# Graph layers on one core: row statistics taken two slabs at a time, and three slabs per block scaled by VectorE instead of GpSimd in the first pass

**Profiler page.** The page is one execution under the profiler, slowest core; times in us unless marked ns, Lnnn a source line. Parts: engine busy times, 40 slices in busy tenths (PEclk is TensorE's granted clock), DMA queues, the critical chain, the costliest instruction groups (busy, mean ns, idle before and its releaser), DMA issues.

```text
span 2772.0 us, 53972 instructions
## 1 busy us (share of the span) xinstructions
PE 2097.7 (76%) x15433; PEld 1878.9 (68%) x15433; DVE 2290.8 (83%) x8235; ACT 2020.7 (73%) x5708; POOL 1612.2 (58%) x2619
## 2 busy tenths in 40 slices
PE   0210009989999985988888878894399999999988
PEld 0100008988889885877777778784288888887877
DVE  4889857888889865899999999989687887867665
ACT  0029975887889856677777776858499999896856
POOL 5016657777777762777646645440477766755440
PEclk9999999998999977989888887977699999997969
DMA  0049966888889865455555555543466666654542
GB/s 14 2 168 382 371 256 215 278 284 265 280 288 303 293 192 200 140 170 181 179 168 174 171 168 160 179 127 113 125 173 185 173 174 178 175 163 134 148 111 96
DMA packets 262164, 523.50 MB, mean 189 GB/s; under 512 B 101225, under 2 KB 102260, under 8 KB 261864
## 3 DMA queue, kind: packets, MB, share of 16 engines
q1 hardware_dynamic: 217325, 451.15, 47.6%
q0 software_dynamic: 43680, 68.58, 11.4%
q10 hardware_dynamic: 859, 0.23, 0.0%
HBM read 324.98 MB, written 194.81 MB: 188 GB/s over the span
## 4 chain that ended last, share of the span: by engine, by line
PE 42%; DVE 32%; ACT 12%; POOL 6%; issue 4%; DMA 3%; SPq 1%; DVEq 0%; ACTq 0%
PE ps L1250 20%; DVE hot_ L920 7%; ACT rows_f_ L1066 6%; POOL got_f_ L687 6%; PE ps L1285 6%; PE ps L1295 6%; PE ps L1235 5%; DVE stat_b_ L855 5%; DVE stat_a_ L855 5%; PE ps L1266 4%; DVE rows_f_ L993 3%; DVE hot_p_ L749 2%; DVE y_f_ L984 2%; DMA got_f_<-table,src_of 2%; DVE low_f_ L894 2%
## 5 line engine op out<-in xcount | busy, mean ns | idle before, releaser
L687 POOL DMA_INDIRECT got_f_<-table,src_of x1365 | 1453.2, 1065 | 833.3 <-issue 372.8
L1250 PE MATMUL ps<-hot_,high_f_ 128*96 128x304 f32 (+46 forms) x3750 | 1029.1, 309 | 189.9 <-DVE hot_ L920 185.9
L1250 PE MATMUL ps<-hot_,low_f_ 128*96 128x304 f32 (+46 forms) x3750 | 998.4, 304 | 0.0
L1250 PEld LDWEIGHTS ps<-hot_,high_f_ 128*96 128x96 f32 (+1 forms) x3750 | 693.4, 185 | 266.4 <-DVE low_f_ L894 109.8
L920 DVE TENSOR_SCALAR hot_<-node_at,dst_of 128x368 fp32r<-128x368 f32 (+33 forms) x1875 | 792.8, 462 | 42.7 <-PE ps L1250 40.9
L1250 PEld LDWEIGHTS ps<-hot_,low_f_ 128*96 128x96 f32 (+1 forms) x3750 | 695.5, 185 | 30.1
L1079 ACT COPY z_f_<-ps 97x1024 f32<-97x1024 f32 (+2 forms) x294 | 300.5, 1022 | 229.1 <-PE ps L1250 228.4
L1091 ACT ACTIVATE y_f_<-ps,ds 128x96 f32<-128x96 f32 x1568 | 388.0, 374 | 82.5 <-PE ps L1266 81.7
L1235 PE MATMUL ps<-ident_f,in_f_ 128*97 128x128 f32 (+1 forms) x1568 | 219.1, 286 | 267.0 <-DMA in_f_<-table 267.0
L855 DVE BATCH_NORM_STATS2 stat_a_<-y_f_ 128x6 f32<-128x96 f32 x1952 | 383.6, 244 | 2.9 <-ACT y_f_ L1091 2.9
L1235 PEld LDWEIGHTS ps<-ident_f,in_f_ 128*97 128x97 f32 (+1 forms) x1568 | 191.9, 176 | 267.3 <-DMA in_f_<-table 267.3
(11 more groups left out here) (117 smaller groups left out, 2620.0 us busy)
## 6 DMA issues: line engine op xcount, KB each, us to landing
x_f_<-in_x SPq DMA_DIRECT2D x146, 384.0 KB, 4.8
table<-rows_f_ SPq DMA_DIRECT2D x98, 396.0 KB
in_f_<-table SPq DMA_DIRECT2D x98, 396.0 KB
table<-rows_f_ SPq DMA_DIRECT2D x98, 392.0 KB
in_f_<-table SPq DMA_DIRECT2D x98, 392.0 KB
table<-rows_f_ SPq DMA_DIRECT2D x98, 388.0 KB
in_f_<-table SPq DMA_DIRECT2D x98, 388.0 KB
skip<-x_f_ SPq DMA_DIRECT2D x97, 384.0 KB, 3.7
```

Of the source, the lines that this page charges most:

```text
L687: pool.indirect_dma_start(out=got_f[g][:, u * w:(u + 1) * w], out_offset=None, in_=table[:, :], in_offset=bass.IndirectOffsetOnAxis(ap=src ...
L1250: last = pe.matmul(acc[0:w, h, :].rearrange("m (s p) -> m s p", p=P)[:, :, p0:p0 + pw], part[:, u * wide_w:u * wide_w + w], hot_view(slot, ...
```

**Starting point.**

| what | value |
|---|---|
| median of three runs | 2771.33 us |
| profiled execution, its own time | 2774.01 us |
| its span, first to last instruction | 2772.0 us |
| mean granted TensorE clock | 0.913 of full speed |
| busy: PE, DVE, ACT, POOL | 76%, 83%, 73%, 58% of the span |
| first pass | 182 to 403 us |
| layer 0, layer 1, last layer | 403 to 1085, 1085 to 1967, 1967 to 2772 us |

**Reference program.**

```
h = relu(layernorm(x))
for layer in 0, 1:                       # with self loops, norm = dis[src]*dis[dst]
    h = layernorm(tanh(segment_sum((h @ W)[src] * norm, dst) + b)) * g + be
x = x + h
h = relu(layernorm(x))
a = h + segment_sum(relu(h[src] + edge_attr), dst)
out = x + h + relu(relu(a @ W1 + b1) @ W2 + b2)
```

**Change tried.**

`moments` issues one `bn_stats` for two slabs: the input is read as 96 pairs, one number of slab s and then one of slab s+1, so that the even statistics are those of slab s and the odd ones those of slab s+1. Four instructions of 192 elements replace eight of 96, and the tile of statistics has three numbers a slab instead of six. `inverse_root` no longer joins halves: one instruction replaces five. The means are read where they lie, as every third number. `moments` waits, before it overwrites a statistics tile, for the instruction that read its means last. There are three ticks in `moments` instead of seven.

In the first pass the three `tensor_scalar` instructions per block move from GpSimd to VectorE, in place, for the block six behind the one whose statistics were just issued; GpSimd has nothing to do in this pass. Two ticks follow `moments` there and one follows the scaling.

```
-            def inverse_root(st, at, mean2_t, var_t, to, c):
+            def inverse_root(st, at, var_t, to, c):
                 dve.wait_ge(v_step, at)
-                dve.tensor_tensor(diff_f[:, 0:c], st[:, 0:c, 1], st[:, 0:c, 4], ALU.subtract).then_inc(v_step, 1)
-                at = step.up()
-                yield True
-                dve.tensor_tensor(mean2_t[:, 0:c], st[:, 0:c, 1], st[:, 0:c, 4], ALU.add)
-                yield True
-                dve.scalar_tensor_tensor(out=sum_f[:, 0:c], in0=st[:, 0:c, 2], scalar=EPS * D, in1=st[:, 0:c, 5],
-                                         op0=ALU.add, op1=ALU.add)
...
+                dve.tensor_scalar(var_t[:, 0:c], st[:, 0:c, 2], 1.0 / D, EPS, ALU.mult, ALU.add).then_inc(v_step, 1)

             def moments(st, i, tile):
-                for s in range(S):
-                    last = dve.bn_stats(st[:, i % 4 * S + s, :], tile[:, s, :])
-                    if s < S - 1:
+                if i % 4 == 0 and id(st) in mean_read:
+                    dve.wait_ge(*mean_read[id(st)])
+                for s in range(0, S, 2):
+                    c = i % 4 * S + s
+                    last = dve.bn_stats(st[:, c:c + 2, :].rearrange("p c k -> p (c k)"),
+                                        tile[:, s:s + 2, :].rearrange("p c d -> p d c"))
+                    if s < S - 2:
                         tick()
...
-                dve.scalar_tensor_tensor(out=shift_a[j][:, 0:c], in0=mean_a[j][:, 0:c], scalar=-0.5,
+                dve.scalar_tensor_tensor(out=shift_a[j][:, 0:c], in0=stat_a[j][:, 0:c, 1], scalar=-1.0,
                                          in1=scale_a[j][:, 0:c], op0=ALU.mult, op1=ALU.mult).then_inc(scales_done, 1)
+                mean_read[id(stat_a[j])] = scales_done, n + 1
+                spreads.up()
...
-        def fast_pool(pool):
-            for i in range(BLOCKS):
-                spread(pool, i)
+            def spread(i):
+                k, j = i % len(x0_f), i // 4 % 2
+                while waiting and spreads.n <= i // 4:
+                    tick()
+                dve.wait_ge(scales_done, i // 4 + 1)
+                for s in range(ROWS_P):
+                    c = i % 4 * S + s
+                    last = dve.tensor_scalar(x0_f[k][:, s, :], x0_f[k][:, s, :], scale_a[j][:, c:c + 1],
+                                             shift_a[j][:, c:c + 1], ALU.mult, ALU.add)
+                last.then_inc(spread_done, 1)
+                tick()

-            for i in range(BLOCKS):
-                at = moments(stat_a[n % 2], i, x0_f[k])
-                if at:
+            for i in range(BLOCKS + 6):
+                if i < BLOCKS:
+                    at = moments(stat_a[n % 2], i, x0_f[k])
+                    tick()
+                    tick()
+                if i >= 6:
+                    spread(i - 6)
+                if i < BLOCKS and at:
                     waiting.append(small0(n, at))
+                if i >= BLOCKS - 1:
+                    rest()
```

More of the change, by code:

```diff
@@ L307, in gnn_kernel @@
             x_f = sbs("x_f", X_RING, [P, S, D])
[L308 to L312, removed]
+            stat_a, stat_b = sbs("stat_a", 2, [P, COLS4, 3]), sbs("stat_b", 2, [P, COLS4, 3])
+            scale_a, shift_a, var_a, rstd_a, var_c = (
+                sbs(n, 2, [P, COLS4]) for n in ("scale_a", "shift_a", "var_a", "rstd_a", "var_c"))
+            neg_f, square_f, gap_f = (sb(n, [P, COLS4]) for n in ("neg_f", "square_f", "gap_f"))
             guess_f, power_f = sb("guess_f", [P, COLS4], i32), sbs("power_f", 3, [P, COLS4], i32)
@@ L690, in fast_pool @@
                         ).then_inc(quad_in[g], 16)
[L692 to L700, removed]
         def prologue_vector(dve):
@@ L851, in batch_free @@
                     dve.wait_ge(stored[n % 3], stored_before(stage, n))
+            mean_read = {}
             def moments(st, i, tile):
-                for s in range(S):
-                    last = dve.bn_stats(st[:, i % 4 * S + s, :], tile[:, s, :])
-                    if s < S - 1:
+                if i % 4 == 0 and id(st) in mean_read:
[5 more added lines that the diff above has]
+                    if s < S - 2:
                         tick()
@@ L867, in small0 @@
                     dve.wait_ge(applied, 4 * n - 4)
-                yield from inverse_root(stat_a[j], at, mean_a[j], var_a[j], rstd_a[j][:, 0:c], c)
+                yield from inverse_root(stat_a[j], at, var_a[j], rstd_a[j][:, 0:c], c)
                 dve.tensor_tensor(scale_a[j][:, 0:c], rstd_a[j][:, 0:c], ds2[:, cols, 0], ALU.mult).then_inc(v_step, 1)
@@ L877, in small0 @@
                 dve.tensor_copy(batch_rows(n, D + 1)[:, 0:c, D], ds2[:, cols, 1]).then_inc(cols_done, 1)
-            for i in range(BLOCKS):
-                k, n = i % len(x0_f), i // 4
-                dve.wait_ge(x0_in[k], 16 * (i // len(x0_f) + 1))
-                at = moments(stat_a[n % 2], i, x0_f[k])
-                if at:
+            spreads = Count()
+            def spread(i):
[11 more added lines that the diff above has]
+                if i < BLOCKS:
+                    k, n = i % len(x0_f), i // 4
+                    dve.wait_ge(x0_in[k], 16 * (i // len(x0_f) + 1))
+                    at = moments(stat_a[n % 2], i, x0_f[k])
[4 more added lines that the diff above has]
+                if i < BLOCKS and at:
                     waiting.append(small0(n, at))
+                if i >= BLOCKS - 1:
+                    rest()
             rest()
@@ L934, in small1 @@
                     dve.wait_ge(applied, (layer + 1) * BLOCKS)
-                yield from inverse_root(stat_a[j], at, mean_a[j], var_a[j], rstd_a[j][:, 0:c], c)
+                yield from inverse_root(stat_a[j], at, var_a[j], rstd_a[j][:, 0:c], c)
                 if layer == 1:
-                    dve.scalar_tensor_tensor(out=shift_a[j][:, 0:c], in0=mean_a[j][:, 0:c], scalar=-0.5,
+                    dve.scalar_tensor_tensor(out=shift_a[j][:, 0:c], in0=stat_a[j][:, 0:c, 1], scalar=-1.0,
                                              in1=rstd_a[j][:, 0:c], op0=ALU.mult, op1=ALU.mult).then_inc(scales_done, 1)
+                    mean_read[id(stat_a[j])] = scales_done, 2 * BATCHES + n + 1
                     return
@@ L944, in small1 @@
                 dve.wait_ge(scales_done, (layer + 1) * BATCHES + n + 1)
-                dve.scalar_tensor_tensor(out=batch_rows(n, D + 3)[:, 0:c, D], in0=mean_a[j][:, 0:c], scalar=0.5,
-                                         in1=scale_a[j][:, 0:c], op0=ALU.mult, op1=ALU.mult)
+                dve.scalar_tensor_tensor(out=batch_rows(n, D + 3)[:, 0:c, D], in0=stat_a[j][:, 0:c, 1], scalar=1.0,
+                                         in1=scale_a[j][:, 0:c], op0=ALU.mult, op1=ALU.mult).then_inc(v_step, 1)
+                mean_read[id(stat_a[j])] = v_step, step.up()
                 yield True
@@ L952, in small2 @@
                 rows_n = batch_rows(n, D + 2)
-                yield from inverse_root(stat_b[j], at, mean_b[j], var_c[j], rows_n[:, 0:c, D + 1], c)
-                dve.scalar_tensor_tensor(out=rows_n[:, 0:c, D], in0=mean_b[j][:, 0:c], scalar=-0.5,
+                yield from inverse_root(stat_b[j], at, var_c[j], rows_n[:, 0:c, D + 1], c)
+                dve.scalar_tensor_tensor(out=rows_n[:, 0:c, D], in0=stat_b[j][:, 0:c, 1], scalar=-1.0,
                                          in1=rows_n[:, 0:c, D + 1], op0=ALU.mult, op1=ALU.mult).then_inc(cols_done, 1)
+                mean_read[id(stat_b[j])] = cols_done, 2 * BATCHES + n + 1
             def shift_x(i):
```

**Estimate beforehand.** ScalarE was taken to bound the first pass, TensorE layer 0 and VectorE layer 1. Terms of +60, +8 and +65 us made +133 on 2774.0, median 2904; the forecast's own range was 2835 to 2985, the overall range 2725 to 2985.

**Outcome.** The kernel now needs 2.4% less time.

The changed kernel takes 2700.57 us (median of four runs, 2698.28 to 2715.57) against 2770.8 before: ratio 0.9762, 95% interval 0.9738 to 0.9785. It is 2.4% faster where 4.8% slower was forecast. The time lies in the bounds of the first rival, "alternation is free" (2716, 2690 to 2750).

The account below looks back on a forecast made before the run.

Parts of the forecast that it names:

- the first rival: Paired statistics: alternating reads cost nothing extra, a pair 0.26 us; first pass 0, layer 1 -50, time 2716; chance 0.20.
- What bounds the kernel: VectorE's changes show one for one in layer 1, hardly in layer 0, in the first pass only once it overtakes ScalarE.
- The paired statistics: In `moments`, a paired `bn_stats` costs 0.44 us against 0.16 for a single one: +0.48 us per block and call.
- The shorter chain: In `inverse_root`, one instruction for five saves VectorE about 0.48 us per batch, 0.12 per block and call.
- The scaling on VectorE: In the first pass, each moved scaling of 96 elements costs 0.18 us, 2.16 us per batch; up to 0.25 possible.
- The sum: Whole kernel by stage: first pass +60, layer 0 +8, layer 1 +65, together +133 us, median 2904.

Follow-up runs that it names:

- the runs on price: Changed kernel with short runs of differently reading instructions ahead of the first pass; statistics of 192 elements cost 0.265 us contiguous, 0.26 from two rows, 0.525 from eight.
- the long chain: Changed kernel with four more small instructions per batch ahead of the inverse root, chain as long as before: 2754.3 us, ratio to before 0.9948.
- the move alone: Kernel before the change, single statistics kept, with VectorE scaling the three slabs six blocks behind: 2804.42 us, ratio to before 1.013.
- the dear pair: Changed kernel with each paired statistics instruction reading 384 neighbouring numbers instead of 192: 2932.25 us, ratio 1.0586.

**Why the prediction was wrong.**

**What bounds the kernel**: right. Layer 1 answered VectorE nearly one for one (60.5 us for 66.3 of its busy time), layer 0 with a third (10.4 for 32.8), and the first pass from the point where VectorE overtook ScalarE.

**The paired statistics**: this is the step that failed. A pair was priced at 0.44 us, which made +0.48 us per block and call; it costs 0.265, which makes -0.22. The reason given was "the rows nearest in kind, far-apart reads by the same engine, show the surcharge every time". The rows were read rightly: L954's successor in the changed kernel still costs 0.12 us (1190.98 to 1191.10) for its reads 392 bytes apart:

```profile
1190.98 0.20 DVE L957 SCALAR_TENSOR_TENSOR rows_f_<-stat_b_,rows_f_ 128x32 f32<-128x32 f32 x1
1191.10 0.62 DVE L832 BATCH_NORM_STATS2 stat_b_<-rows_f_ 128x6 f32<-128x192 f32 x2
```

But they show single reads, each of another place. In the pair every 16 bytes are read four times within eight reads, and that is free (0.265 us). "Far from the read just before" was taken for "not read lately"; no row of the trace could tell the two apart, and I gave the one that I chose 0.70. How soon a place is read again is my reading of the runs on price, and not all of their steps fit it; that the pair pays no surcharge is measured.

The rule of the Trainium skill, Advanced Engine Details and Errata, section Memory Cachelines, that accesses to another line each time are slowed, read by its letter fails for the pair (0.265 us, as contiguous). The cycle table of the Trainium skill, VectorE: DVE Perf Modes, section on the TRN2 errata, makes the pair 250 cycles, an estimate of 0.26 us: the trace agrees for the pair, and not for eight rows (0.525 us for the same 192 elements).

**The shorter chain**: -0.12 per block and call was about right as VectorE's work; the long chain put back 21.2 us in layer 1, 0.11 for each of 2 x 98 calls. Of the layer's time it gave back 12.6 us, with 11 us of the median not placed. Layer 1's -60.5 lies between the rival's -50 and the -68 of VectorE's work alone.

**The scaling on VectorE**: under-priced. It costs 0.24 us, nearly the upper bound of 0.25 that I named, because both scalars cost. This made the first pass VectorE's even with cheap pairs (+9.6, where the rival said 0), and the move alone cost 38.8 us. ScalarE waits there, but for the scales of the next batch (`shift_a`, 22 times in the pass) and not, as I had it, for `spread_done` (once).

**The sum**: right as a mechanism, as the dear pair showed (2932 with 0.47 us a pair). The time lies 24 us below the range: its low end of 2725 stood inside the rival's bounds and left their better half out. The rival did not come true term by term either: it had the first pass at 0 and layer 1 at -50, and the profiled execution has the last layer's 13 us besides.

**What to carry to other kernels.**

A rate read from 32-element instructions should not be stretched over a different order of addresses: before pricing a strided read, ask how soon the same 16 bytes are read again (within eight reads was free here, within 32 was not), and when the sign hangs on that, let the range reach across both cases. Two rows can share one statistics instruction on this engine at the price of 96 elements more and one start less. When work moves onto an engine that is a little faster than the bound, price it at the upper end first; here the move threw away some 10 us of the first pass, and the engine that it was taken from could have carried a third more.

**What the runs showed of the hardware that I had not expected.**

Alternating between two rows of neighbouring numbers costs VectorE nothing at any distance tried (0.265 us for 192 elements), three rows almost nothing (0.283), four 0.385 and eight 0.53; two rows of every fourth number cost 0.423. A row of 96 at step 4 costs 0.23 us against 0.163. Each per-partition scalar of a scaling adds 0.06 us to the 0.12 that it takes with none. Transfers of the first pass moved 384 GB/s over the pass with four slabs on GpSimd, against 345 before.
